# A constant entry in the normalised rows: biases and weight sums inside the products, softmax sums on VectorE

## The chip, the cores and the metric

The kernel runs on one core of a Trainium2 chip. TensorE multiplies into PSUM (8 banks of 512 columns of 32-bit values on 128 partitions), VectorE (DVE) and ScalarE (ACT) read PSUM and the on-chip memory SBUF, GpSimd (POOL) reads SBUF. Each engine works through its own instructions in order and waits on semaphores that the others raise. The metric is device time in microseconds, the median over runs. All values are 32-bit floats, which TensorE multiplies in several passes: one 128x512 product shows as two matmul instructions in the trace.

## The reference, cut to what matters

The reference is a four-layer network on x of 32 graphs x 256 nodes x 128 features; each layer adds a graph part and a feed-forward part, each on the layer-normalised x. The change touches the feed-forward of layers 0 and 1, which begin and end alike ("slices"):

```
xn = (x - mean) / sqrt(var + 1e-5)
fx = xn @ W_fx + b_fx                      # 8 heads x 64
xm = xn @ W_x + b_x                        # 8 heads x 64
sw = softmax((xm @ W_slice + b_slice) / temperature, axis=-1)     # 64 slices per head
snorm = sw.sum(tokens)
st = einsum('bhnc,bhng->bhgc', fx, sw) / (snorm + 1e-5)[..., None]
out_slice = mix(st)     # layer 0: a two-way state-space scan; layer 1: attention among the 64 slices
out = einsum('bhgc,bhng->bhnc', out_slice, sw) @ W_out + b_out
x = x + out
```

The slice tokens can be computed as (sum over tokens of sw times xn) times W_fx, plus snorm times b_fx. That is how the kernel does it, before and after.

## The kernel before

One core does all eight stages one after the other. In the two stages concerned, `stage_l0_ffn` (L971) and `stage_l1_ffn` (L707), a step handles a pair of graphs, 512 tokens in four tiles of 128 (`G4 = 4`), and there are 16 steps. Everything is written out: each engine has its own list of instructions, ordered by hand, with counted semaphores between them. The parts of step n = i + 1 that lead to the slice tokens are interleaved with the mixing part of step i, so that in iteration i each engine alternates between both.

The leading part, by helper function:

- `slices_norm_vector`, `slices_norm_pool`, `slices_scale_vector` normalise the four tiles into `xn_all` (L488); `slices_turn_tensor` transposes them through bank 2 (L510), and ScalarE copies them out (L518).
- `logits_tensor` (L530, L532): one product with the folded weights `wc` for a tile into bank t % 2, and a second one that adds the bias row `bc` by a matrix `row0` whose first row is ones. Tiles 2 and 3 wait for the exponentials of tiles 0 and 1, whose banks they take.
- `largest_vector` (L540) finds the negated maximum per head; `exponentials_scalar` (L551) issues eight exponentials of 64 columns, one per head, each with its accumulator output (the row sum), which the trace shows as a second instruction, ACTIVATION_READ_ACCUMULATOR.
- `normalise_vector` (L563, L565): reciprocal of the sums, product with the exponentials.
- `token_sums_tensor` (L574): xn times sw for one graph of the pair; ScalarE copies it to `tt` (L583). The first token sum needs tiles 0 and 1, the second one tiles 2 and 3.
- `weight_sums_tensor` (L592): per head, tile and graph a product of sw with one column of ones, which gives `snorm` in bank 1; `weight_sums_vector` (L603 to L607) adds the epsilon, copies, inverts, and scales the bias `bfx` by `snorm`.
- `slice_tokens_tensor` (L617): `tt` times `wfx`, per head, into bank 2; `slice_tokens_vector` (L627, L630) adds the scaled bias and divides.
- `turned_weights_tensor` (L642) transposes sw of a tile through bank t % 2, ScalarE copies it out (L650). Tile 1 uses bank 1 and waits until `snorm` has been read.

The mixing part, in layer 0: the slice tokens are transposed (L1113) and projected (L1120 for the time steps, L1131, L1138); VectorE turns the time steps through a softplus (L1316 to L1339), GpSimd and VectorE spread them into decays (L1089, L1339), VectorE does a short convolution (L1347, L1353) and, after ScalarE's tanh (L1279), the streams (L1362 to L1372). `weighted` multiplies decays and streams (L1377 to L1392, the last of what the scan needs is L1388); the scan is `scanned` (L1172); then gating, transposes (L1179) and a projection (L1187), the output projection (L663), the product with the turned weights (L684), and the sum onto x (L701). In layer 1: query, key and value (L767, L770), scores (L779), VectorE's masks and maxima (L903, L908), ScalarE's exponentials with accumulators (L852), the normalisation (L913, L915), the transposes (L786), the product with the values (L795), then L663, L684 and L701 as in layer 0.

The order on TensorE in one iteration of layer 0 is: L1113, logits of tile 0, L1120, L1131, logits 1, L1138, logits 2, decays L1147, logits 3, decays, first token sum, streams out (L1155 to L1163), second token sum, weight sums, scan, slice tokens, turned weights, L1179, L1187, L510, L663, L684. In layer 1: L758, logits 0, L767, L770, logits 1, L779, logits 2, first token sum, logits 3, L786, second token sum, L795, weight sums, slice tokens, L663, turned weights, L684, L510.

## Time and profile before

| what | value |
|---|---|
| median of 3 runs | 6595.73 us (6592.1 to 6596.86) |
| the profiled execution, its own time | 6598.52 us |
| span of its trace | 6596.6 us |
| TensorE busy with matmuls | 4868.7 us (74%) |
| VectorE busy | 3811.8 us (58%) |
| ScalarE busy | 1997.6 us (30%) |
| GpSimd busy | 727.1 us (11%) |

The shares are averages over eight stages with different limits. A timeline row gives start, duration, engine, line and operation, output and inputs, shapes and the number of merged instructions; in brackets stands how long the engine was idle before it and what ended that. "Granted clock" (PEclk) is the part of TensorE's full clock of 2.4 GHz that it was given; it has two levels, 1.00 and 0.50, and a value between them means that the stretch holds both.

### The profile page before, as it was taken

The page shows a single profiled execution, that of the slowest core. Times are in us where ns is not written, and L with a number is a line of the kernel's source. Part 1 is how long each engine was busy: PE and PEld are TensorE (multiplying, and loading weights), DVE is VectorE, ACT ScalarE, POOL GpSimd, SP SyncE. Part 2 cuts the span into 40 slices and gives each one's busy share as a digit, 9 for nine tenths or more (in the row PEclk, how much of TensorE's full clock was granted, in tenths as well). Part 3 has the DMA queues.
Part 4 walks back from the last instruction along what each step waited for, and adds up shares of the span by engine and source line. Part 5 has one row for each costly group of instructions (what it writes and reads, how often), then busy time and mean ns, then how long its engine had stood idle before and what let it go on. Part 6 is the DMA issues. An engine that isn't in the chain of part 4 may idle for free. (4 is left out here: it accounts for less than half of the span.)

```text
span 6596.6 us, 92575 instructions
## 1 busy us (share of the span) xinstructions
PE 4868.7 (74%) x28238; PEld 3723.7 (56%) x28238; DVE 3811.8 (58%) x18446; ACT 1997.6 (30%) x6005; POOL 727.1 (11%) x957
## 2 busy tenths in 40 slices
PE   5777688898778888799888888888888010168485
PEld 4666466676655665688676666665555010146464
DVE  3333344545434444455687888787878999735223
ACT  2333233333224455355422222232322000013132
POOL 0000000000010000000011111100001000017332
PEclk7555688888798889899998999899989555599798
DMA  1000000000000000100000000000000000001356
GB/s 30 0 0 0 29 1 1 1 1 1 2 7 2 1 1 1 41 1 1 1 1 1 1 1 1 1 1 1 1 1 1 0 0 0 2 4 47 109 167 187
DMA packets 84824, 107.56 MB, mean 16 GB/s; under 512 B 13064, under 2 KB 64912, under 8 KB 84368
## 3 DMA queue, kind: packets, MB, share of 16 engines
q1 hardware_dynamic: 75152, 82.89, 4.3%
q0 software_dynamic: 9216, 19.19, 0.8%
q8 instruction: 212, 3.47, 0.2%
q14 instruction: 244, 2.00, 0.1%
HBM read 78.68 MB, written 23.37 MB: 15 GB/s over the span
## 5 line engine op out<-in xcount | busy, mean ns | idle before, releaser
L1953 PE MATMUL PS<-xnT,l2f_w 128*128 128x512 f32 x1024 | 557.7, 671 | 0.0
L1958 PE MATMUL PS<-l2f_w,l2f_hT 128*128 128x128 f32 x4096 | 539.4, 288 | 7.0 <-DVE l2f_acc L2109 7.0
L2027 ACT ACTIVATE l2f_hT<-PS,l2f_b 128x512 f32<-128x512 f32 x512 | 351.5, 687 | 570.0 <-PE PS L1953 548.7
L1958 PEld LDWEIGHTS PS<-l2f_w,l2f_hT 128*128 128x128 f32 x4096 | 500.1, 200 | 7.4 <-issue 7.4
L2908 POOL TENSOR_TENSOR hh_scalars<-hh_scalars,hh_half 128x1 f32<-128x1 f32 x256 | 169.9, 664 | 1464.7 <-DVE hh_scalars L2919 1464.7
L1662 PE MATMUL PS<-l2g_hT,l2g_wih 128*128 128x128 f32 (+3 forms) x1152 | 304.6, 417 | 11.8 <-DVE l2g_hT L1798 11.8
L1953 PEld LDWEIGHTS PS<-xnT,l2f_w 128*128 128x128 f32 x1024 | 191.5, 208 | 140.0 <-issue 140.0
L301 PE MATMUL PS<-l0g_v,l0g_pT 128*128 128x32 f32 x1024 | 221.7, 391 | 47.6 <-issue 35.2
L301 PEld LDWEIGHTS PS<-l0g_v,l0g_pT 128*128 128x128 f32 x1024 | 215.1, 319 | 71.0 <-issue 71.0
L1662 PEld LDWEIGHTS PS<-l2g_hT,l2g_wih 128*128 128x128 f32 x1152 | 219.8, 197 | 62.6 <-DVE l2g_hT L1798 19.8
L1718 ACT ACTIVATE l2g_gates<-PS,l2g_bias 128x128 f32<-128x128 f32 (+3 forms) x576 | 202.6, 424 | 156.0 <-PE PS L1668 119.7
L2882 PEld LDWEIGHTS PS<-ident,hh_v 128*128 128x128 f32 x768 | 114.6, 202 | 215.6 <-DVE hh_v L2935 202.0
L2882 PE MATMUL PS<-ident,hh_v 128*128 128x128 f32 x768 | 151.0, 308 | 97.5 <-DVE hh_v L2935 96.9
L2893 PEld LDWEIGHTS PS<-hh_v,hh_a 128*128 128x128 f32 x1280 | 180.0, 198 | 68.7 <-ACT hh_v_row L2901 60.1
L2641 ACT ACTIVATE l3f_hT<-PS,l3f_pk 128x256 f32<-128x256 f32 x284 | 117.4, 471 | 326.2 <-PE PS L2607 324.0
L551 ACT ACTIVATE l0f_sw<-PS,l0f_mx 128x64 f32<-128x64 f32 x512 | 153.0, 330 | 190.8 <-DVE l0f_mx L540 190.8
L2872 PEld LDWEIGHTS PS<-hh_xe 128*128 128x128 f32 x768 | 113.2, 201 | 165.7 <-issue 89.7
L2901 ACT ACTIVATE hh_v_row<-PS 128x256 f32<-128x256 f32 (+1 forms) x256 | 84.2, 329 | 399.5 <-PE PS L2882 399.5
L2893 PE MATMUL PS<-hh_v,hh_a 128*128 128x1 f32 x1280 | 176.7, 249 | 35.3 <-ACT hh_v_row L2901 25.5
L2903 ACT ACTIVATE hh_p_row<-PS,hh_scalars 128x256 f32<-128x256 f32 (+1 forms) x256 | 107.8, 421 | 309.7 <-DVE hh_scalars L2965 309.7
L3618 PE MATMUL PS<-ident,eb_z 128*128 128x128 f32 x4 | 1.1, 428 | 264.8 <-PEq L3055 264.8
L2887 PE MATMUL PS<-hh_a,hh_v 128*128 128x256 f32 (+1 forms) x768 | 192.6, 362 | 0.0
(679 smaller groups left out, 11997.3 us busy)
## 6 DMA issues: line engine op xcount, KB each, us to landing
l3f_pk<-L_ffn_pack_dram SPq DMA_DIRECT2D x71, 580.0 KB, 4.0
l3f_xs<-routed_rows SPq DMA_DIRECT2D x71, 132.0 KB, 2.2
l3f_yb<-routed_y SPq DMA_DIRECT2D x32, 256.0 KB, 4.4
l2f_w<-L_ffn_W_dram SPq DMA_DIRECT2D x16, 256.0 KB
out_dram<-x_resident SPq DMA_DIRECT2D x16, 256.0 KB, 4.4
l0f_inw<-L_ffn_hy_in_w_T_dram SPq DMA_DIRECT2D x1, 2336.0 KB, 8.6
routed_y<-l3f_y,l3f_slot POOLq DMA_INDIRECT x142, 3.6
routed_rows<-l3f_rows,l3f_at POOLq DMA_INDIRECT x128, 2.3
```

Of the source, the lines that this page charges most:

```text
L301: last = nc.tensor.matmul(PS[:, 2, h * DH:(h + 1) * DH], pT[:, h * NT + j, :], v[:, (u // NT) * NT + j, h * DH:(h + 1) * DH], start=(j == ...
L551: last = nc.scalar.activation(a.sw[:, t, h * G:(h + 1) * G], PS[:, t % 2, h * G:(h + 1) * G], ACT.Exp, bias=a.mx[:, t % 2, h:h + 1], accum ...
L1662: ins = nc.tensor.matmul(out(g), wih[:, p - 1, g, :], windows(src, p, t), start=(t == 0 or g % 2 == 0), stop=(t == 0))
L1718: nc.scalar.activation(gates[:, c, g, 0:size], PS[:, 3 * c + bank, at:at + size], ACT.Tanh if g == 2 else ACT.Sigmoid, bias=bias[:, 0, p - ...
L1953: nc.tensor.matmul(PS[:, 2 + k, :], w1[:, e, k * PT:(k + 1) * PT], core.xnT[:, :], start=True, stop=True).then_inc(s["h_psum"], 1)
L1958: last = nc.tensor.matmul(PS[:, e_bank(e), t * PT:(t + 1) * PT], hT[:, e % 2, k, t * PT:(t + 1) * PT], w2[:, e, k, :], start=(k == 0), sto ...
L2027: nc.scalar.activation(hT[:, e % 2, k, :], PS[:, 2 + k, :], ACT.Gelu, bias=b1[:, e, k:k + 1]).then_inc(s["gelu_done"], 1)
L2641: nc.scalar.activation(hT[:, g % 2, k, :], PS[:, 2 + 2 * (g % 2) + k // 2, (k % 2) * GROUP:(k % 2 + 1) * GROUP], ACT.Gelu, bias=b1(g, k)). ...
L2882: last = nc.tensor.matmul(PS[:, self.small, t * PT:(t + 1) * PT], self.vb[:, t:t + 1].to_broadcast([PT, PT]), self.core.ident[:, :], start ...
L2887: last = nc.tensor.matmul(PS[:, self.wide, c0:N], self.vb[:, t:t + 1].to_broadcast([PT, PT]), self.A[:, t, c0:N], start=(t == tiles[0]), s ...
L2893: last = nc.tensor.matmul(PS[:, self.small, N + 2 + t:N + 3 + t], self.A[:, j, t * PT:(t + 1) * PT], self.vb[:, j:j + 1], start=(j == tile ...
L2908: self.core.nc.gpsimd.tensor_tensor(self.sc[:, 2:3], self.sc[:, 0:1], self.half[:, :], ALU.pow)\
```

## The change

The last of the 128 features of the normalised rows is no longer stored: the rows of layer normalisation sum to zero over the features, so the last one is minus the sum of the others. Its place holds the constant 1 (written once, `memset` of `xn_all[..., D - 1]`; `slices_scale_vector` now writes 127 features). The weights are folded for this once per stage: the last row of `wc` and of `wfx` is subtracted from all rows, and the bias is put in its place. A new block does that with two 128x512 products that spread the last row over all partitions, and four VectorE operations.

With this the bias product of the logits (L532) is gone. `wfx` gets a 65th column per head that picks the constant entry, so that the slice-token products also give the weight sums; `weight_sums_tensor`, `weight_sums_vector` and the scaled bias are gone. The slice tokens take 4 x 65 columns in each of banks 1 and 2, and tile 1 of the turned weights, which uses bank 1, waits for `st_ready`, as does `slices_turn_tensor`. `slice_tokens_vector` now adds the epsilon, inverts and multiplies, all after the slice-token products.

The exponentials of L551 and L852 have no accumulator output any more. VectorE sums each tile with a `tensor_reduce` ahead of the reciprocal: four a step in each layer, and two more in layer 1's attention. ScalarE no longer waits for `rsum_done`.

```diff
 def logits_tensor(core, pe, s, a, n, t):
     nc.tensor.matmul(PS[:, t % 2, :], core.xnT_all[:, n % 2, t * PT:(t + 1) * PT],
-                     a.wc[:, :, :].rearrange("p h g -> p (h g)"), start=True, stop=False)
-    nc.tensor.matmul(PS[:, t % 2, :], a.row0[:, :], a.bc[:, :, :].rearrange("p h g -> p (h g)"),
-                     start=False, stop=True).then_inc(s["logits_psum"], 1)
+                     a.wc[:, :, :].rearrange("p h g -> p (h g)"), start=True, stop=True).then_inc(s["logits_psum"], 1)
...
 def exponentials_scalar(core, act, s, a, n, t):
     act.wait_ge(s["max_done"], G4 * n + t + 1)
-    if G4 * n + t >= 2:
-        act.wait_ge(s["rsum_done"], G4 * n + t - 1)
     for h in range(H8):
         last = nc.scalar.activation(a.sw[:, t, h * G:(h + 1) * G], PS[:, t % 2, h * G:(h + 1) * G], ACT.Exp,
-                                    bias=a.mx[:, t % 2, h:h + 1], accum_out=a.sm[:, t % 2, h:h + 1])
+                                    bias=a.mx[:, t % 2, h:h + 1])
...
 def normalise_vector(core, dve, s, a, n, t):
+    nc.vector.tensor_reduce(a.sm[:, t % 2, :], sw, AX.X, ALU.add).then_inc(s["sum_done"], 1)
+    dve.wait_ge(s["sum_done"], G4 * n + t + 1)
     nc.vector.reciprocal(a.rsum[:, t % 2, :], a.sm[:, t % 2, :]).then_inc(s["rsum_done"], 1)
...
-def weight_sums_tensor(core, pe, s, a, n):
-def weight_sums_vector(core, dve, s, a, n):
...
 def slice_tokens_tensor(core, pe, s, a, n):
         for h in range(H8):
-            last = nc.tensor.matmul(PS[64 * b:64 * b + 64, 2, h * C:(h + 1) * C], a.tt[:, b, h * G:(h + 1) * G],
-                                    a.wfx[:, h * C:(h + 1) * C], start=True, stop=True)
+            at = (h % half) * (C + 1)
+            last = nc.tensor.matmul(PS[64 * b:64 * b + 64, 1 + h // half, at:at + C + 1], a.tt[:, b, h * G:(h + 1) * G],
+                                    a.wfx[:, h, :], start=True, stop=True)
...
 def slice_tokens_vector(core, dve, s, a, n):
     dve.wait_ge(s["st_psum"], n + 1)
-    dve.wait_ge(s["bfx_scaled"], n + 1)
-    nc.vector.tensor_tensor(a.sc[:, :], a.sc[:, :], PS[:, 2, :], ALU.add).then_inc(s["st_sum"], 1)
+    nc.vector.tensor_scalar(by_bank(a.snorm[:, 0, :]), sums[:, :, :, C], 1e-5, None, ALU.add).then_inc(s["snorm_eps"], 1)
+    nc.vector.reciprocal(a.snorm[:, 1, :], a.snorm[:, 0, :]).then_inc(s["rnorm_done"], 1)
+    nc.vector.tensor_tensor(a.st[:, :].rearrange("p (k h c) -> p k h c", k=2, h=half), sums[:, :, :, 0:C],
+                            by_bank(a.snorm[:, 1, :]).unsqueeze(3).to_broadcast([PT, 2, half, C]), ALU.mult)\
+        .then_inc(s["st_ready"], 1)
...
 def turned_weights_tensor(core, pe, s, a, n, t):
     if t == 1:
-        pe.wait_ge(s["snorm_eps"], 2 * (n + 1))
+        pe.wait_ge(s["st_ready"], n + 1)
```

## Rows read from the trace of the kernel before

**Rows 1.** Tile views of the slice tokens: min/median/max ns, first and last start.

```profile
L630 DVE TENSOR_TENSOR l0f_st<-l0f_scaled,l0f_snorm x16: 691/692/694, 759.6 to 1732.3; 128x512 f32<-128x512 f32 x16
...
L630 DVE TENSOR_TENSOR l1f_st<-l1f_scaled,l1f_snorm x16: 691/691/692, 2023.1 to 2625.8; 128x512 f32<-128x512 f32 x16
```

**Rows 2.** Timeline of TensorE in layer 0: one step, another's weight sums, the last scan.

```profile
1183.94 3.78 PE L574 MATMUL PS<-l0f_sw,xn 128*128 128x512 f32 x4 [2.44 <-DVE l0f_sw L565]
1187.65 6.59 PE L592 MATMUL PS<-ones,l0f_sw 128*64 128x1 f32 x64
1194.16 7.09 PE L1172 MATMUL PS<-l0f_xdt,l0f_decay 128*128 128x64 f32 x32
1201.18 3.31 PE L617 MATMUL PS<-l0f_wfx,l0f_tt 128*64 128x64 f32 x32
...
1208.87 3.84 PE L1187 MATMUL PS<-l0f_ygT,l0f_how 128*128 128x128 f32 x32 [0.74 <-ACT l0f_ygT L1301]
...
1219.83 0.60 PE L1113 MATMUL PS<-ident,l0f_st 128*128 128x128 f32 x4
...
1221.13 1.02 PE L532 MATMUL PS<-l0f_bc,l0f_row 128*128 128x512 f32 x2
...
1240.13 1.93 PE L530 MATMUL PS<-l0f_wc,xnT 128*128 128x512 f32 x2 [2.84 <-ACT l0f_sw L551]
...
1317.79 3.78 PE L574 MATMUL PS<-l0f_sw,xn 128*128 128x512 f32 x4 [2.52 <-DVE l0f_sw L565]
1321.50 4.01 PE L592 MATMUL PS<-ones,l0f_sw 128*64 128x1 f32 x64
1325.44 4.79 PE L1172 MATMUL PS<-l0f_xdt,l0f_decay 128*128 128x64 f32 x22
...
1768.69 7.06 PE L1172 MATMUL PS<-l0f_xdt,l0f_decay 128*128 128x64 f32 x32 [4.13 <-DVE l0f_decay L1388]
```

**Rows 3.** Stretches: length, busy time and count per engine, granted clock, DMA.

```profile
2309.02:2328.98 19.96, 14.49 (x62) 7.48 (x61) 11.87 (x24) 15.90 (x86) 0.00 (x0) 1.00 0.00 0
2335.60:2340.60 5.00, 5.00 (x58) 4.88 (x57) 1.00 (x4) 0.00 (x0) 0.00 (x0) 0.54 0.00 0
1187.65:1194.10 6.45, 6.45 (x65) 6.45 (x64) 1.15 (x2) 0.60 (x1) 0.00 (x0) 0.50 0.00 0
1194.20:1201.20 7.00, 7.00 (x34) 6.88 (x33) 1.60 (x5) 0.00 (x0) 0.00 (x0) 0.50 0.01 2
1208.90:1213.00 4.10, 4.10 (x36) 4.01 (x36) 0.00 (x0) 0.26 (x1) 0.00 (x0) 1.00 0.00 0
```

**Rows 4.** Timeline of VectorE and GpSimd in layer 0.

```profile
1185.84 2.36 DVE L1388 TENSOR_TENSOR l0f_decay<-l0f_decay,l0f_gm 128x1024 f32<-128x1024 f32 x2
...
1194.33 0.17 DVE L603 TENSOR_SCALAR l0f_snorm<-PS 128x8 f32<-128x8 f32 x1 [5.53 <-issue]
...
1228.79 2.94 POOL L1089 TENSOR_TENSOR l0f_spread<-l0f_above,l0f_av 128x1024 f32<-128x1024 f32 x1 [24.41 <-DVE l0f_av L1337]
...
1230.12 2.16 DVE L565 TENSOR_TENSOR l0f_sw<-l0f_sw,l0f_rsum 128x512 f32<-128x512 f32 x1
...
1250.46 0.20 DVE L563 RECIPROCAL l0f_rsum<-l0f_sm 128x8 f32<-128x8 f32 x1 [0.65 <-ACT l0f_sw L551]
```

**Rows 5.** Groups by line, layer 0: busy us, mean ns, idle before.

```profile
L540 DVE TENSOR_REDUCE l0f_mx<-PS 128x8 f32<-128x512 f32 x64 | 42.6, 683 | 26.9 <-PE PS L532 26.4
```

**Rows 6.** Timeline of ScalarE: a tile's exponentials; activations without accumulators, layer 2.

```profile
745.03 0.31 ACT L551 ACTIVATE l0f_sw<-PS,l0f_mx 128x64 f32<-128x64 f32 x1 [1.60 <-DVE l0f_mx L540]
...
747.27 0.24 ACT L551 ACTIVATION_READ_ACCUMULATOR l0f_sw<-PS,l0f_mx 128x1 f32 x1
...
2938.66 1.14 ACT L1718 ACTIVATE l2g_gates<-PS,l2g_bias 128x128 f32<-128x128 f32 x4 [3.10 <-PE PS L1668]
```

**Rows 7.** Timeline of TensorE in layer 1, one step.

```profile
2321.02 1.98 PE L574 MATMUL PS<-l1f_sw,xn 128*128 128x512 f32 x4 [1.83 <-DVE l1f_sw L565]
...
2328.98 3.63 PE L574 MATMUL PS<-l1f_sw,xn 128*128 128x512 f32 x4 [3.39 <-DVE l1f_sw L565]
...
2333.47 4.13 PE L592 MATMUL PS<-ones,l1f_sw 128*64 128x1 f32 x61
...
2340.60 3.03 PE L663 MATMUL PS<-l1f_wout,l1f_osT 64*64 64x128 f32 x32
```

More of the change, by code:

```diff
@@ L460, in _ @@
                         ps = PS[:, 2 + odd, 0:KK * G].rearrange("p (k g) -> p k g", k=KK)
-                        link(nc.vector.tensor_tensor(self.bc[:, odd:H8:2, :], ps,
+                        link(nc.vector.tensor_tensor(bc[:, odd:H8:2, :], ps,
                                                      bs[:, :].unsqueeze(1).to_broadcast([PT, KK, G]), ALU.add))
-                        link(nc.vector.tensor_tensor(self.bc[:, odd:H8:2, :], self.bc[:, odd:H8:2, :], tinv,
-                                                     ALU.mult))
+                        link(nc.vector.tensor_tensor(bc[:, odd:H8:2, :], bc[:, odd:H8:2, :], tinv, ALU.mult))
+            with nc.Block() as block:
+                @block.tensor
+                def _(pe):
+                    for bank, x in ((0, self.wc), (1, raw)):
+                        last = nc.tensor.matmul(PS[:, bank, :], last_row.to_broadcast([PT, PT]),
+                                                x[:, :, :].rearrange("p h g -> p (h g)"), start=True, stop=True)
+                    last.then_inc(folded, 1)
+                @block.vector
+                def _(dve):
+                    link = Chain(dve, chain)
+                    link.n = 6
+                    dve.wait_ge(folded, 2)
+                    for bank, out, x, bias in ((0, self.wc[:, :, :], self.wc, bc), (1, self.wfx[:, :, 0:C], raw, bfx)):
+                        link(nc.vector.tensor_tensor(out, x[:, :, :], by_head(PS[:, bank, :]), ALU.subtract))
+                        link(nc.vector.scalar_tensor_tensor(out=out, in0=bias[:, :, :], scalar=last_row, in1=out,
+                                                            op0=ALU.mult, op1=ALU.add))
 def slices_norm_vector(core, dve, s, n):
@@ L506, in slices_turn_tensor @@
     if n:
-        pe.wait_ge(s["st_sum"], n)
+        pe.wait_ge(s["st_ready"], n)
     for t in range(G4):
@@ L583, in token_sums_scalar @@
     nc.scalar.activation(a.tt[:, b, :], PS[:, 2 - 2 * b, :], ACT.Copy).then_inc(s["tt_ready"], 1)
-def weight_sums_tensor(core, pe, s, a, n):
-    nc, PS = core.nc, core.PS
-    for b in range(PAIR):
-        for h in range(H8):
-            for j in range(NT):
-                last = nc.tensor.matmul(PS[64 * b:64 * b + 64, 1, h:h + 1], a.sw[:, NT * b + j, h * G:(h + 1) * G],
-                                        core.ones[:, 0:1], start=(j == 0), stop=(j == NT - 1))
-    last.then_inc(s["snorm_psum"], 1)
-def weight_sums_vector(core, dve, s, a, n):
-    nc, PS = core.nc, core.PS
-    dve.wait_ge(s["snorm_psum"], n + 1)
-    if n:
-        dve.wait_ge(s["st_ready"], n)
-    nc.vector.tensor_scalar(a.snorm[:, 0, :], PS[:, 1, 0:H8], 1e-5, None, ALU.add).then_inc(s["snorm_eps"], 1)
-    nc.vector.tensor_copy(a.snorm[:, 2, :], PS[:, 1, 0:H8]).then_inc(s["snorm_eps"], 1)
-    dve.wait_ge(s["snorm_eps"], 2 * (n + 1))
-    nc.vector.reciprocal(a.snorm[:, 1, :], a.snorm[:, 0, :]).then_inc(s["rnorm_done"], 1)
-    nc.vector.tensor_tensor(a.sc[:, :].rearrange("p (h g) -> p h g", h=H8), a.bfx[:, :].rearrange("p (h g) -> p h g", h=H8),
-                            a.snorm[:, 2, :].unsqueeze(2).to_broadcast([PT, H8, C]), ALU.mult).then_inc(s["bfx_scaled"], 1)
 def slice_tokens_tensor(core, pe, s, a, n):
     nc, PS = core.nc, core.PS
+    half = H8 // 2
     for b in range(PAIR):
@@ L912, in attention @@
                     dve.wait_ge(s["sc_exp"], 2 * i + odd + 1)
+                    nc.vector.tensor_reduce(half(1, odd), at[:, odd, :, :], AX.X, ALU.add).then_inc(s["sc_sum"], 1)
+                    dve.wait_ge(s["sc_sum"], 2 * i + odd + 1)
                     nc.vector.reciprocal(half(2, odd), half(1, odd)).then_inc(s["sc_rsum"], 1)
@@ L1437, in _ @@
                     weighted(i)
-                    if more:
-                        weight_sums_vector(core, dve, s, a, n)
                     biased_vector(core, dve, s, a, i)
```

48 lines of the change are left out of this document (22 added, 26 removed).

## The prediction

> **What bounds the kernel now.** I read four views: the tile view of the slice tokens for the length of a step, the timeline of TensorE and VectorE over one step of each stage, the granted clock by stretches, and the groups by line for durations. The tile view shows that the last VectorE operation on the slice tokens (L630) repeats 15 times from 759.6 to 1732.3 us in layer 0 and from 2023.1 to 2625.8 us in layer 1 [rows 1]: 64.85 and 40.18 us a step. These two loops are 1575 us of the span, and the change touches little else.
>
> In layer 0 TensorE works through its queue nearly without a pause. The rows to see are those after the second token sum (L574, 1183.94): 64 weight-sum matmuls with one column each (L592, 6.59 us), then the scan (L1172) at 1194.16 [rows 2]. The scan's last operand is VectorE's product L1388, which began its pair at 1185.84 and was done at 1188.20, and VectorE then idles 5.53 us until the weight sums are there [rows 4]. So the scan waits 6 us for nothing but L592. Everything behind it in the step (gating, projection, return, the next slice tokens) follows from the scan. The same rows also show pauses of 2.44 us (before L574) and 2.84 us (before L530, 1240.13): there TensorE waits for VectorE and ScalarE, and matmul time saved ahead of such a pause is not saved.
>
> In layer 1 the pauses before the two token sums are 1.83 and 3.39 us, and after the second one TensorE runs L592, L617 and L663 in a row to 2343.6 [rows 7]. In the 19.96 us up to the second token sum VectorE is busy 11.87 us [rows 3].
>
> TensorE's granted clock belongs to the picture. During L592 and the scan in layer 0 it is 0.50 (1.2 GHz), during the projection L1187 it is 1.00 (2.4 GHz); in layer 1 the stretch of late L592 and L617 has 0.54 [rows 3]. In a step where L592 took only 4.01 us, and in the last step, where there is no L592, the scan still needed 7 us (7.06 in the last) [rows 2].
>
> **The change, part by part. ScalarE.** Eight exponentials with their accumulator reads start at 745.03 and the last read ends at 747.51 [rows 6]: 2.48 us, 0.29 us from start to start (0.31 and 0.24 long, 7 spacings). Without the reads: the nearest row without an accumulator is L1718, four 128x128 activations with a bias in 1.14 us, first 0.37, so 0.257 from start to start [rows 6]. Half the columns cannot cost more; the bounds are 0.13 (all of it scales) and 0.29 (reading was free). I take 0.20, as 64 columns fewer save about 0.05: 7 x 0.20 + 0.33 = 1.73 us, 0.75 less a tile, and about 0.9 less for the eight 128x128 exponentials of the attention in layer 1.
>
> The Trainium skill (ScalarE: Activation LUTs, What ACT_TABLE_LOAD costs) gives 280 ns + 0.833 ns an element with a pointer bias, less 93 ns of overlap back to back. That is an estimate of 0.24 us for 64 columns and 0.29 for the 128 of L1718, where the trace has 0.257, so I stay with the row; by the page each tile would save 0.4 us instead of 0.75, and the sum below would be some 9 us smaller.
>
> **VectorE.** Each tile gains a 128x512 reduction. L540 is the same shape, 0.683 us [rows 5]; with the step to the reciprocal 0.72. The bounds are 0.6 (it overlaps its neighbour) and 0.75. That is four a step in layer 0 and six in layer 1. Removed are the scaled bias (L607) and its sum (L627), one copy, and what remains is a small add, a reciprocal and one product, 1.1 us in all, now all behind the slice-token matmuls.
>
> **TensorE.** Removed per step: 64 matmuls of L592 and the bias pair of L532 for each of four tiles (1.02 us a pair [rows 2], 0.86 of it queue time). The 65th column in L617 costs nothing that a row could show: 32 matmuls at 0.10 us each, 2% wider. New: tile 1's transposes (L642) wait for the slice tokens, because their sums now lie in bank 1.
>
> **Layer 0, one step.** (a) From the turned slice tokens (L1113, 1219.83) to the next second token sum. L532 out of the way and a shorter first exponential bring the time-step exponential, which is queued behind it on ScalarE, 0.86 + 0.75 = 1.6 us forward, and with it the softplus chain on VectorE. The first normalisation gains a reduction there, but its product already takes 2.16 us instead of 0.69 because it lasts until GpSimd's 2.94 us product L1089 ends (1228.79 to 1231.73) [rows 4]; the reduction fits under that wait. What hides it is L1089; without that cover it costs 0.7 to 0.9. So the convolution starts 1.6 us earlier. Two exponential tiles stand between it and VectorE's streams: -1.5. Then the fourth maximum, a normalisation, the next statistics and the last normalisation. VectorE idled 0.65 us there for the exponentials [rows 4]; now it works through, and two reductions cost 1.44 - 0.65 = 0.8. Sum: -1.6 - 1.5 + 0.8 = -2.3.
>
> The Trainium skill (SBUF — State Buffer, Who interferes with whom) says that a reduction never contends with GpSimd while a two-input product does. The 2.16 us agree for the product; no row here shows the reduction. Were it to wait as well, the gain would shrink by at most 0.9 us x 15 = 14 us.
>
> (b) L592 goes: the scan began 10.22 us after the second token sum where L592 took 6.59 (9 of 15 steps) and 7.65 where it took 4.01 (6 of 15) [rows 2]. Now the scan waits for L1388, which ends about 4.3 us after the token sum's start, as it did at 1188.2 [rows 4]. -5.9 and -3.3, mean -4.9. (c) From the scan's start to L1187 it is 14.71 us now [rows 2]. Walked anew: scan 7.0, L617 2.9, tile 0 of the turned weights 0.5, tile 1's wait for add, reciprocal and product (0.2 + 0.23 + 0.69 less tile 0) 0.7, three tiles with their copies 1.7, the gated rows' transposes 0.5 and their copy 0.7: 14.0. I take -0.5. I leave the scan at 7 us, since both kinds of step without a slow L592 before it show that [rows 2]. Layer 0: -2.3 - 4.9 - 0.5 = -7.7, x 15 = **-116 us**.
>
> **Layer 1, one step.** Up to the second token sum VectorE takes six reductions, 4.3 us, into 8.1 us of idle [rows 3, 5]. Walking its queue: first maximum 0.86 earlier, attention scores 1.1 earlier, the second normalisation 0.45 earlier (11.5 us after L758 instead of 12.0). TensorE, done with its third logits at 7.4 instead of 10.0 on the same count, now pauses 4.1 us instead of 1.83. Pauses of 2.44 and 3.39 us were followed by four matmuls in 3.78 and 3.63 us, the one of 1.83 by 1.98 [rows 2, 7]; so I expect 3.7. That pushes the fourth maximum 0.6 later, and two more reductions bring the second token sum to 20.7 instead of 19.96: +0.7. Behind it L592 goes, 4.1 us (2333.47 to L617, whose 32 take 3.0 of the 7.1 up to 2340.60) [rows 7]. Tile 1 of the turned weights waits until VectorE has copied the projection (0.7), added, inverted and multiplied (1.2); of these 1.9 us tile 0 and the copies hide 0.7: +1.2. Sum -2.2; with L617 and L663 at full clock, which L592's low clock takes from them now [rows 3], another -1 each, -4.2. Between them, no row tells how they run without L592: -3.2 x 15 = **-48 us**.
>
> **Set-up and first round.** A new block per layer: two 128x512 products in four passes at the low clock, 3.8 us as L574 [rows 2], four VectorE passes of 0.7, a barrier: +7. The first round of each layer loses one L592 (4.0 to 6.6 us) and one bias pair (1.0, or twice that at the low clock) [rows 2] and gains tile 1's wait: -5.5. Together 2 x 1.5 = +3. The normalised rows shrink from 128 to 127 elements, under 1%, nothing to see.
>
> **Sum.** 6598.5 (the profiled execution) - 116 - 48 + 3 = 6437.5; that execution was 2.8 us above the median of the runs shown, so **6435**.
>
> **Rivals.** *The clock comes back* (0.22): with L592 gone the scan, L617 and L663 run at full speed. Up to 3.5 us of the scan, 1 more in layer 1: 6435 - 52 - 15 = 6368; half of it, 6400. For: those stretches are at half only after L592 or a pause. Against: the scan's 7.06 without L592 [rows 2]. The Trainium skill (TensorE: Matmul & The Clock Gate, Part 1) says the throttled state is the default and activity releases it; by that rule L592's thin matmuls hold the clock down, which fits layer 1's 0.54 but not the last scan.
>
> *VectorE becomes the bound* (0.20): the reductions are nowhere covered, the exponentials save nothing (0.29 stays), layer 1 gains 1 us a step. 6435 + 14 (L1089 covers nothing) + 22 (two exponential tiles of 0.75) + 33 (2.2 in layer 1) = 6504.
>
> *Slower* (0.04): TensorE, now pausing longer, stays at 1.2 GHz from L1187 to the pause at 1237.3, 28 us at 1.00 today [rows 2, 3]. Each microsecond there doubles; up to +420 us, 6855. It decides from (161 + 13) / 15 = 12 us of stretch a step. Against: L1187 reaches 1.00 today straight out of a 20 us low stretch.
>
> *No change* (0.03): L592 filled a pause that something else then fills, 6590. Against: L1388's end 6 us before the scan.
>
> **Chances and range.** Forecast 0.51, with its own range 6400 to 6475. For 8 in 10 I take in the clock rival's far end and the VectorE rival: **6365 to 6507**. A measurement of this kernel tells 0.2% (13 us) from no change. Faster 0.93, same 0.03, slower 0.04.
>
> **What would show it.** The scan starts within 1 us of L1388's end; layer 0's step is 57 us, layer 1's 37; exponentials start 0.20 apart; the pause before the first token sum of layer 1 is about 4 us and the sum after it takes 3.7; a pause of 0.7 (layer 0) and 1.2 to 1.5 us (layer 1) stands before tile 1's transposes. Wrong would be: the scan's clock, a reduction far from 0.7 us, or a pause before the second token sum of layer 0 that grows past 5 us.

## The result, and the profile after

The changed kernel takes 6414.40 us (median of 4 runs, 6406.04 to 6437.63) beside 6596.30 us of the kernel before on the same chip (4 runs, 6592.10 to 6604.54): a ratio of 0.9728, 95% interval 0.9701 to 0.9756. The forecast was 6435 us. The profiled execution is the 6437.63 us one, with a span of 6435.8 us; a second profile of the same kernel, taken later, is of 6412.08 us, and the difference between the two turns out to matter.

The tile view of the slice tokens answers to [rows 1] (the last VectorE operation on them is now L629):

```profile
L629 DVE TENSOR_TENSOR l0f_st<-PS,l0f_snorm x16: 691/691/693, 762.1 to 1622.6; 128x512 f32<-128x512 f32 x16
...
L629 DVE TENSOR_TENSOR l1f_st<-PS,l1f_snorm x16: 691/691/692, 1912.1 to 2469.4; 128x512 f32<-128x512 f32 x16
```

First to last start, divided by 15, is the step: 57.37 us in layer 0 (64.85 before) and 37.15 in layer 1 (40.18). That is 112 and 45 us. The set-up of layer 0 costs 2.5 us (first start 762.1, before 759.6), the stretch between the two loops is 1.3 us shorter (289.5, before 290.8), and what follows layer 1 is 4.4 us shorter (3966.4, before 3970.8). Together 160.8 us, the difference of the spans.

One step of layer 0 on TensorE's timeline, to be laid beside [rows 2]:

```profile
1058.34 0.60 PE L1110 MATMUL PS<-ident,l0f_st 128*128 128x128 f32 x4
...
1076.30 1.14 PE L549 MATMUL PS<-l0f_wc,xnT 128*128 128x512 f32 x2 [2.99 <-ACT l0f_sw L566]
1078.03 3.75 PE L1144 MATMUL PS<-l0f_spread,l0f_below 128*128 128x512 f32 x4 [0.59 <-ACT l0f_decay L1269]
...
1087.54 3.65 PE L591 MATMUL PS<-l0f_sw,xn 128*128 128x512 f32 x4 [0.76 <-DVE l0f_sw L582]
1091.95 4.88 PE L1169 MATMUL PS<-l0f_xdt,l0f_decay 128*128 128x64 f32 x32 [0.76 <-DVE l0f_decay L1383]
1096.76 3.36 PE L611 MATMUL PS<-l0f_wfx,l0f_tt 128*64 128x65 f32 x32
1100.05 1.12 PE L642 MATMUL PS<-ident,l0f_sw 128*128 128x128 f32 x4
1101.34 1.17 PE L642 MATMUL PS<-ident,l0f_sw 128*128 128x128 f32 x8 [0.17 <-DVE l0f_st L629]
...
1104.52 3.84 PE L1184 MATMUL PS<-l0f_ygT,l0f_how 128*128 128x128 f32 x32 [0.74 <-ACT l0f_ygT L1296]
```

The weight sums are gone, and the scan (L1169) starts 4.41 us after the second token sum (L591), released by VectorE's product L1383, where it had waited for the queue. The scan is not at 7 us in every step: in this profile 9 of 15 take 4.7 to 6.4 us, the others 7.06. (The pause of 0.76 us before L591 is that of the step shown; over the 15 steps it is 0.7 to 2.9 us.) On VectorE, ScalarE and GpSimd the same step shows what [rows 4] and [rows 6] show of before:

```profile
1060.56 1.75 ACT L566 ACTIVATE l0f_sw<-PS,l0f_mx 128x64 f32<-128x64 f32 x8 [0.99 <-DVE l0f_mx L557]
...
1065.71 2.93 POOL L1086 TENSOR_TENSOR l0f_spread<-l0f_above,l0f_av 128x1024 f32<-128x1024 f32 x1 [22.89 <-DVE l0f_av L1332]
...
1066.81 0.68 DVE L578 TENSOR_REDUCE l0f_sm<-l0f_sw 128x8 f32<-128x512 f32 x1
...
1067.75 1.43 DVE L582 TENSOR_TENSOR l0f_sw<-l0f_sw,l0f_rsum 128x512 f32<-128x512 f32 x1
...
1089.44 2.36 DVE L1383 TENSOR_TENSOR l0f_decay<-l0f_decay,l0f_gm 128x1024 f32<-128x1024 f32 x2
```

Eight exponentials take 1.75 us (2.48 before). The new reduction L578 runs beside GpSimd's product at its usual 0.68 us; the product L582 behind it is still held until GpSimd is done (1.43 us, ending 0.5 us after it).

Layer 1, against [rows 7], with the granted clock of two stretches from the windows view (the last three numbers are clock, DMA share and GB/s):

```profile
2187.35 3.78 PE L591 MATMUL PS<-l1f_sw,xn 128*128 128x512 f32 x4 [4.13 <-DVE l1f_sw L582]
2190.92 1.92 PE L549 MATMUL PS<-l1f_wc,xnT 128*128 128x512 f32 x2
...
2197.34 3.42 PE L591 MATMUL PS<-l1f_sw,xn 128*128 128x512 f32 x4 [3.27 <-DVE l1f_sw L582]
...
2201.61 1.86 PE L611 MATMUL PS<-l1f_wfx,l1f_tt 128*64 128x65 f32 x32
2203.40 1.97 PE L663 MATMUL PS<-l1f_wout,l1f_osT 64*64 64x128 f32 x32
...
2207.32 1.09 PE L642 MATMUL PS<-ident,l1f_sw 128*128 128x128 f32 x8 [1.37 <-DVE l1f_st L629]
```

```profile
2187.40:2191.00 3.60, 3.60 (x5) 1.53 (x6) 3.42 (x7) 1.96 (x9) 0.00 (x0) 0.50 0.00 0
...
2200.70:2205.00 4.30, 4.30 (x79) 4.23 (x80) 0.46 (x1) 1.66 (x3) 0.00 (x0) 1.00 0.01 4
```

The pause before the first token sum has grown from 1.83 to 4.13 us, and that sum and logits 3 behind it run at 1.2 GHz; in return the slice tokens (L611) and the projection (L663) are at 2.4 GHz, where they had 0.54 before [rows 3].

### The profile page after: what moved, and what is told of

It is laid out like the page before. It is cut to its first block and busy times, and to the rows that moved or that the text cites. A ratio compares the mean times of both kernels' runs of the same rounds, so it can differ in the third digit from the quotient of the medians.

```text
span 6435.8 us, 86738 instructions
## 1 busy us (share of the span) xinstructions
PE 4624.3 (72%) x25942; PEld 3503.7 (54%) x25942; DVE 3872.6 (60%) x18520; ACT 1898.3 (29%) x4853; POOL 726.0 (11%) x957
## 5 line engine op out<-in xcount | busy, mean ns | idle before, releaser
L591 PE MATMUL PS<-l1f_sw,xn 128*128 128x512 f32 x128 | 113.2, 1039 | 116.3 <-DVE l1f_sw L582 116.3
```

The source lines that it names most:

```text
L591: last = nc.tensor.matmul(PS[:, 2 - 2 * b, :], core.xn_all[:, n % 2, NT * b + j, :], a.sw[:, NT * b + j, :], start=(j == 0), stop=(j == NT ...
```

## The experiments

The table holds every kernel that ran. Steps are from the tile view as above. The parts of a step are means over 15 steps of the timeline, from start to start: *turned* is the transposes of the slice tokens (L1110 in layer 0, L758 in layer 1), *sum 1* and *sum 2* the two token sums, *proj* L1184; the scan is its duration. (The parts go from one turning to the next and so count the first and last steps a little differently from the tile view; differences between kernels agree.) The medians come from four measurements, each with the kernel before beside it, to which the ratio refers; changed_again, idle_pair, attn_scalar_warm and best are of one measurement. Runs of one kernel spread by up to 1% (6542.92 to 6605.56 us for the kernel before in one of the four), and what follows layer 1, the same code everywhere, takes 3964 to 3983 us in these profiles; differences below 20 us are therefore read from steps and not from medians.

| kernel | median us | ratio to before [95%] | L0 step | turned to sum 2 | sum 2 to scan | scan | scan to proj | L1 step | turned to sum 1 | turned to sum 2 | sum 2 to turned |
|---|---|---|---|---|---|---|---|---|---|---|---|
| before | 6596.3 | 1 | 64.85 | 31.65 | 9.07 | 7.04 | 13.96 | 40.18 | 12.00 | 19.96 | 20.38 |
| changed | 6414.4 | 0.9728 [0.9701, 0.9756] | 57.37 | 29.19 | 4.41 | 5.91 | 13.60 | 37.15 | 11.73 | 21.65 | 15.71 |
| changed_again | 6403.6 | 0.9721 [0.9669, 0.9773] | 57.15 | 29.21 | 4.41 | 5.70 | 13.37 | 35.93 | 11.73 | 20.66 | 15.48 |
| sums_only | 6597.8 | 1.0015 [0.9995, 1.0034] | 63.52 | 30.07 | 9.68 | 7.09 | 13.60 | 41.83 | 13.44 | 22.38 | 19.61 |
| sums_on_scalar | 6430.0 | 0.9757 [0.9738, 0.9777] | 59.61 | 30.79 | 4.41 | 6.52 | 14.26 | 34.39 | 10.34 | 18.47 | 16.13 |
| mixed_sums | 6404.7 | 0.9713 [0.9695, 0.9731] | 57.34 | 29.19 | 4.41 | 5.86 | 13.59 | 34.39 | 10.33 | 18.47 | 16.13 |
| idle_sums_l0 | 6515.8 | 0.9882 [0.9866, 0.9899] | 63.87 | 29.21 | 10.05 | 7.09 | 14.44 | 35.75 | 11.73 | 20.65 | 15.30 |
| idle_sums_l1 | 6488.7 | 0.9865 [0.9837, 0.9894] | 55.62 | 29.19 | 4.41 | 4.86 | 11.85 | 41.91 | 11.73 | 21.28 | 20.84 |
| idle_pair | 6451.7 | 0.9798 [0.9747, 0.9849] | 57.37 | 30.07 | 4.41 | 5.37 | 12.73 | 38.05 | 13.44 | 23.02 | 15.24 |
| warm_l1 | 6379.9 | 0.9680 [0.9661, 0.9699] | 57.37 | 29.19 | 4.41 | 5.90 | 13.60 | 33.86 | 11.73 | 19.71 | 14.36 |
| warm_l0 | 6384.6 | 0.9688 [0.9672, 0.9704] | 54.99 | 29.21 | 5.69 | 3.68 | 9.92 | 35.93 | 11.73 | 20.66 | 15.48 |
| mixed_warm | 6335.3 | 0.9610 [0.9594, 0.9626] | 54.97 | 29.21 | 5.67 | 3.68 | 9.92 | 32.44 | 10.34 | 18.29 | 14.36 |
| attn_scalar_warm | 6342.6 | 0.9635 [0.9584, 0.9685] | 54.97 | 29.19 | 5.69 | 3.68 | 9.91 | 33.23 | 11.73 | 19.07 | 14.36 |
| best | 6322.8 | 0.9601 [0.9550, 0.9651] | 53.94 | 29.21 | 4.41 | 3.82 | 10.16 | 32.44 | 10.34 | 18.29 | 14.36 |

**One part alone: sums_only.** The kernel before, with the row sums moved to VectorE (ScalarE's wait for `rsum_done` falls away with them) and nothing else.

```diff
 for h in range(H8):
     last = nc.scalar.activation(..., ACT.Exp,
-                                bias=a.mx[:, t % 2, h:h + 1], accum_out=a.sm[:, t % 2, h:h + 1])
+                                bias=a.mx[:, t % 2, h:h + 1])
...
+nc.vector.tensor_reduce(a.sm[:, t % 2, :], sw, AX.X, ALU.add).then_inc(s["sum_done"], 1)
+dve.wait_ge(s["sum_done"], G4 * n + t + 1)
 nc.vector.reciprocal(a.rsum[:, t % 2, :], a.sm[:, t % 2, :]).then_inc(s["rsum_done"], 1)
```

> The kernel before with one part of the change: VectorE sums the softmax rows (slices of both layers, attention of layer 1), ScalarE's accumulators are not read; the weight sums and the bias product on TensorE stay. My theory: layer 0 gains about 1.5 us a step and layer 1 loses about 1 us a step, so 6580 to 6600 us against 6596 us, that is no change by its own; all of the gain of the whole change then comes from the TensorE part. Rival, this part carries a third of the gain or more: 6535 us or less.

6597.81 us, no change that can be told. Layer 0 gains 1.33 us a step (20 us), layer 1 loses 1.65 (25 us). The half of the change that its description names last is worth nothing by itself, and the rival (a third of the gain) falls.

**The same part taken out: sums_on_scalar.** The changed kernel with the accumulators read again in both layers and in the attention, the wait for `rsum_done` back, and no reductions.

> The changed kernel with its row sums taken back to ScalarE's accumulators, in the softmax of the slices of both layers and in the attention of layer 1; VectorE's eight reductions are gone, the folded weights stay. My theory: in layer 0 the chain through the exponentials is 2 x 0.75 us longer by the reads and 2 x 0.7 us shorter by the reductions that VectorE no longer makes in front of the second token sum, and the reads also delay ScalarE's evictions, so a step is 1 to 1.5 us longer than 57.4 us; in layer 1 VectorE loses 6 reductions of 0.7 us, some 4 of which lie ahead of the second token sum, so a step is 1 us shorter than 37.15 us. In sum within 15 us of the changed kernel, 6400 to 6430 us. Rival one, the accumulator reads were a large part of the gain: 40 us or more above the changed kernel, over 6450 us. Rival two, the reductions on VectorE cost what the reads had cost: faster than the changed kernel by 20 us or more, under 6395 us.

6430.0 us, 16 us above the changed kernel's median; by steps layer 0 is 2.2 us longer and layer 1 2.8 us shorter (1.5 against the second profile). The signs are those expected, both sizes larger, and neither rival holds. In layer 0 the second token sum is 1.60 us later than in the changed kernel, nearly the 1.58 us that sums_only gains there; the other 0.66 us of the 2.2 lie behind the scan's start, where the changed kernel itself varies. So the TensorE part of the change has nearly all of the gain without the moved sums: 6430.0 us is 164 us below the 6594.15 us of the kernel before in the same measurement. In layer 1 the shorter queue of VectorE lets the first token sum start 1.39 us earlier.

**Each on its better engine: mixed_sums.** Row sums on VectorE in layer 0, on ScalarE's accumulators in layer 1.

```diff
+    sums = dict(accum_out=a.sm[:, t % 2, h:h + 1]) if a.tag == "l1f" else {}
     last = nc.scalar.activation(..., ACT.Exp,
-                                bias=a.mx[:, t % 2, h:h + 1])
+                                bias=a.mx[:, t % 2, h:h + 1], **sums)
...
+    if a.tag != "l1f":
+        nc.vector.tensor_reduce(a.sm[:, t % 2, :], sw, AX.X, ALU.add).then_inc(s["sum_done"], 1)
```

> The changed kernel with the row sums on VectorE in layer 0 and on ScalarE's accumulators in layer 1 (slices and attention). From the steps of the two kernels that had them all on one engine: 57.4 us in layer 0 and 34.4 us in layer 1, some 41 us below the changed kernel, about 6375 us. Rival, the two layers do not add up (the layer 1 gain of the kernel with all sums on ScalarE came from something else): 6400 us or more.

The steps add up as expected to the hundredth (57.34 and 34.39 us), the time does not: 6404.7 us, where the rival began. More than half of the gap of 30 us is the base: I had counted from the profile with 37.15 us in layer 1, and three other profiles with the changed kernel's code in that layer have 35.75 to 35.93. The rest lies after layer 1, where this execution needed 3983.0 us and those of the changed kernel 3966.4 and 3964.0, with the same code. A gain of 1.5 to 2.8 us a step in layer 1 is thus shown by the trace and not by the median.

**The weight sums put back as idle work: idle_sums_l0 and idle_sums_l1.** 64 products of the form of the removed ones, into unused columns, read by nothing, at the old place in one layer at a time.

```diff
+def idle_sums_tensor(core, pe, s, a, n):
+    for b in range(PAIR):
+        for h in range(H8):
+            for j in range(NT):
+                nc.tensor.matmul(PS[64 * b:64 * b + 64, 1, 300 + h:301 + h],
+                                 a.sw[:, NT * b + j, h * G:(h + 1) * G], core.ones[:, 0:1],
+                                 start=(j == 0), stop=(j == NT - 1))
...
                         token_sums_tensor(core, pe, s, a, n, 1)
+                        idle_sums_tensor(core, pe, s, a, n)
                     scanned(i)
```

> The changed kernel with 64 products of the form of the removed weight sums put back at their old place in layer 0 (between the second token sum and the scan), written to unused columns and read by nothing. Theory, they delay the scan by 4.9 us a step, since the scan needs VectorE's product that ends 4.4 us after the second token sum begins, and nothing else covers them: 74 us, about 6490 us; the scan then takes 7.06 us in all steps, not in half of them, which may add up to 18 us: step of 62 to 63 us in layer 0. Rival, TensorE's queue is not what the scan waits for and most of the sums are covered: less than 3 us a step, under 6460 us.

Layer 0 goes back to 63.87 us a step and the kernel to 6515.75 us, 101 us above the first median of the changed kernel (97 by the steps of layer 0) and more than theory and rival said. The timeline of TensorE:

```profile
1052.86 3.78 PE L591 MATMUL PS<-l0f_sw,xn 128*128 128x512 f32 x4 [2.81 <-DVE l0f_sw L582]
1056.57 6.59 PE L609 MATMUL PS<-ones,l0f_sw 128*64 128x1 f32 x64
1063.09 7.09 PE L1179 MATMUL PS<-l0f_xdt,l0f_decay 128*128 128x64 f32 x32
```

All 15 scans take 7.1 us again (5.91 in the changed kernel), and the scan starts 5.64 us later. So the weight sums cost their own time on the path, and the scan behind them its clock.

> The changed kernel with 64 products of the form of the removed weight sums put back at their old place in layer 1 (between the attended products and the slice tokens); they write to unused columns and nothing reads them. Theory, they cost their own 4.1 us a step and the clock of what follows: slice tokens 1.86 to 3.0 us and the projected products 1.97 to 3.0 us as before the change, 6.3 us a step, 95 us in all, about 6510 us with a step of 43.4 us in layer 1 (less what the later wait for the slice tokens absorbs, 1.4 us a step: 6490 us). Rival, they cost only their own time, the clock after them is as without them: 60 us, about 6475 us, and the slice tokens stay at 1.9 us.

6488.69 us and 41.91 us a step in layer 1, 4.8 above the first and 6.0 above the second profile of the changed kernel. The timeline, and the clock of the first and the second part of the sums and of the slice tokens behind them:

```profile
2208.10 4.48 PE L609 MATMUL PS<-ones,l1f_sw 128*64 128x1 f32 x61
...
2212.72 2.98 PE L621 MATMUL PS<-l1f_wfx,l1f_tt 128*64 128x65 f32 x29
2215.62 2.63 PE L673 MATMUL PS<-l1f_wout,l1f_osT 64*64 64x128 f32 x32
```

```profile
2208.10:2210.20 2.10, 2.10 (x45) 2.10 (x41) 0.00 (x0) 0.60 (x1) 0.00 (x0) 1.00 0.00 0
2210.20:2212.70 2.50, 2.50 (x30) 2.50 (x29) 0.00 (x0) 0.00 (x0) 0.00 (x0) 0.50 0.00 0
2212.70:2215.60 2.90, 2.90 (x34) 2.80 (x32) 0.00 (x0) 0.00 (x0) 0.00 (x0) 0.50 0.00 0
```

In this step 29 of the 32 slice-token products take 2.98 us (all 32 take 1.86 without the sums) and the projection 2.63 (1.97 without): the sums begin at a granted clock of 1.00, it falls to 0.50 while they run, with no pause of TensorE in between, and it is still there in the slice tokens. That is not so in every step: in 11 of 15 the 29 products take 2.9 to 3.0 us, in the other 4 they take 1.68. The theory's 6490 us is met, and the rival (own time only) falls.

**The bias pair put back as idle work: idle_pair.** One more product of the same size ahead of each logits product.

```diff
+    if n:
+        idle_tensor(core, a, n, 4 if t == 3 and a.tag == "l1f" else 2, 1)
     nc.tensor.matmul(PS[:, t % 2, :], core.xnT_all[:, n % 2, t * PT:(t + 1) * PT],
```

> The changed kernel with one more product of 128x128 by 128x512 ahead of each product of the logits from the second item on, in both layers, written to a free bank and read by nothing: it takes the place of the bias product that the change removed. Theory, in layer 0 the two that lie ahead of the exponentials of tile 1 delay these by 0.9 to 1.7 us and the one at logits 3 by 0.9 more or none, and the second token sum with them: 1 to 2.5 us a step; in layer 1 the pauses take most of it, 0 to 1 us a step; in sum 15 to 45 us above the changed kernel, 6430 to 6460 us. Rival, they lie in TensorE's pauses in layer 0 too, and cost nothing: within 10 us of the changed kernel of the same call.

6451.7 us, 48 above the changed kernel measured beside it (changed_again), so the rival falls; but the place was wrong, and the number is met by luck. In layer 0 the second token sum is 0.87 us later and the step is not longer than in the first profile, since the part behind the scan's start is 0.87 us shorter, with shorter scans (5.37 us). The pair also shortens the pause before logits 3 (from 2.99 to 1.38 us), which may be why; it is not shown, because kernels with the changed kernel's code in layer 0 have scans of 4.86 to 5.91 us by themselves. In layer 1 the two pairs ahead of the attention scores delay the first token sum by 1.71 us, and the step is 38.05 us, 0.9 above the first and 2.1 above the second profile of the changed kernel.

**TensorE kept at work: warm_l1 and warm_l0.** Dense products that nothing reads, in the pauses, into free banks. In warm_l1 four before the first and three before the second token sum; in warm_l0 three before logits 3 and two before the scan.

```diff
+def idle_tensor(core, a, n, bank, count):
+    for _ in range(count):
+        nc.tensor.matmul(PS[:, bank, :], core.xnT_all[:, n % 2, 0:PT],
+                         a.wc[:, :, :].rearrange("p h g -> p (h g)"), start=True, stop=True)
...
                         logits_tensor(core, pe, s, a, n, 2)
+                        idle_tensor(core, a, n, 2, 4)
                         token_sums_tensor(core, pe, s, a, n, 0)
...
                     if more:
+                        idle_tensor(core, a, n, 7, 3)
                         token_sums_tensor(core, pe, s, a, n, 1)
```

> The changed kernel with seven products of 128x128 by 128x512 that nothing reads, in the two pauses of TensorE in layer 1: four ahead of the first token sum (pause 4.13 us) and three ahead of the second (3.27 us), each in a free bank. Theory, the pauses lower the granted clock: with them filled the first token sum takes 1.9 us instead of 3.78, logits 3 takes 1.0 instead of 1.9, the second token sum 1.9 instead of 3.4; VectorE gets logits 3 earlier, so the second token sum begins 1.5 to 2 us earlier and a step is 2.5 to 3.5 us shorter than 37.15 us, 40 to 50 us in all, about 6370 us. Rival, the idle products only take up TensorE and the clock does not follow them: 6410 us or more.

6379.86 us and 33.86 us a step, 3.3 less than in the first profile, from which the theory was reckoned (2.1 less than in the second): the theory holds, the rival falls. Both token sums take 1.98 us in all 15 steps. The timeline of layer 1, and the granted clock in the first token sum (1.00, where it was 0.50 in the changed kernel):

```profile
2195.24 3.60 PE L607 MATMUL PS<-l1f_wc,xnT 128*128 128x512 f32 x8
2199.54 1.99 PE L591 MATMUL PS<-l1f_sw,xn 128*128 128x512 f32 x4 [0.70 <-DVE l1f_sw L582]
2201.36 1.02 PE L549 MATMUL PS<-l1f_wc,xnT 128*128 128x512 f32 x2
...
2203.70 2.74 PE L607 MATMUL PS<-l1f_wc,xnT 128*128 128x512 f32 x6
2207.52 1.98 PE L591 MATMUL PS<-l1f_sw,xn 128*128 128x512 f32 x4 [1.08 <-DVE l1f_sw L582]
```

```profile
2199.60:2201.40 1.80, 1.80 (x5) 0.84 (x6) 1.73 (x4) 1.49 (x8) 0.00 (x0) 1.00 0.00 0
```

> The changed kernel with five products of 128x128 by 128x512 that nothing reads in layer 0: three in the pause of 2.99 us ahead of logits 3, two between the second token sum and the scan. Theory, the pause ahead of logits 3 is where the clock of layer 0 falls: with it filled the second pair of decays takes 1.9 us instead of 3.75, the token sums 1.9 instead of 3.2 to 3.6, the scan 4 us in every step, the slice tokens 1.9 instead of 3.4; 3 to 4 us a step off 57.4 us, 45 to 60 us in all, about 6360 us. Rival, VectorE and ScalarE set the stretch and the faster products only lengthen the pauses: 6400 us or more.

6384.57 us and 54.99 us a step, 2.4 less instead of 3 to 4 (and 0.6 less than the 55.62 that idle_sums_l1 reached with the changed kernel's code in this layer). All scans are at 3.68 us. What was missed: logits 3 through the first token sum get faster, but the second token sum cannot start sooner (29.21 us as before, VectorE and ScalarE set it), so a new pause of 3.19 us opens before it, and it runs at 1.2 GHz (3.5 to 3.8 us). The two idle products behind it take 1.88 us at full clock in 5 of 15 steps, the one below among them, and 2.0 to 3.2 us in the others, where the low clock lasts into them:

```profile
1068.67 1.06 PE L1168 MATMUL PS<-l0f_fcd,l0f_xc 128*128 128x8 f32 x8
1072.92 3.46 PE L591 MATMUL PS<-l0f_sw,xn 128*128 128x512 f32 x4 [3.19 <-DVE l0f_sw L582]
1076.21 1.88 PE L607 MATMUL PS<-l0f_wc,xnT 128*128 128x512 f32 x4
1077.93 3.68 PE L1177 MATMUL PS<-l0f_xdt,l0f_decay 128*128 128x64 f32 x32
```

**Both together: mixed_warm, attn_scalar_warm and best.** mixed_warm joins mixed_sums with the idle products of both layers (two and four in layer 1).

> Row sums on VectorE in layer 0 and on ScalarE in layer 1, and idle products in the pauses of both layers: three ahead of logits 3 and two ahead of the scan in layer 0, two ahead of the first and four ahead of the second token sum in layer 1. Theory, layer 0 goes to 54 us a step and layer 1 to 32.5 us: 100 to 120 us below the changed kernel, about 6305 us. Rival, the gains overlap, because in layer 1 the kernel with the sums on ScalarE has its first token sum at full clock already: 6340 us or more.

6335.3 us; layer 1 as expected (32.44 us), layer 0 at the 54.97 us of warm_l0 where I had hoped for 54. The time is between the theory and the rival.

attn_scalar_warm leaves only the attention's sums on ScalarE.

> Idle products in both layers as in the kernel with mixed sums (three and two in layer 0, three and three in layer 1), all row sums of the slices on VectorE, only those of the attention of layer 1 on ScalarE's accumulators. Layer 0 at 55.0 us a step as there. Layer 1: VectorE is rid of the two reductions that delay its largest values of logits 3, and ScalarE's exponentials of the slices stay short; theory, 32.0 to 33.0 us a step, as good as all sums on ScalarE (32.44 us), about 6335 us. Rival, the reductions of tiles 2 and 3 are what counts: 33.9 us as with all sums on VectorE, 6355 us.

33.23 us, between the two theories: of the 1.4 us a step by which all sums on ScalarE beat all on VectorE in a warm layer 1 (33.86 to 32.44), the attention is worth 0.6 (the number of idle products differs, but a pause is left before each token sum in all three).

best adds three idle products in layer 0, in the pause that warm_l0 had opened.

```diff
                     streams_out(i)
                     if more:
+                        idle_tensor(core, a, n, 0, 3)
                         token_sums_tensor(core, pe, s, a, n, 1)
```

> The kernel with mixed sums and idle products in both layers, and three idle products more in layer 0, in the pause of 3.19 us ahead of the second token sum that the earlier ones had opened. Theory, this token sum takes 1.9 us instead of 3.46 and the scan starts when VectorE's product is there, 4.4 us after the token sum's start instead of 5.0 us: 0.6 us a step, 9 us in all, about 6325 us. Rival, the pause ahead of the scan comes back and the scan falls to half clock in some steps, or TensorE is late for the token sum: 6335 us or more.

6322.8 us, 81 us below the changed kernel measured beside it; the step of layer 0 is 53.94 us, 1.0 shorter instead of 0.6: the 5.0 us from token sum to scan had been read in one step, and over 15 steps it was 5.67. The scan starts when VectorE's product is there, and the pauses that are left cost no clock:

```profile
1063.15 2.82 PE L612 MATMUL PS<-l0f_wc,xnT 128*128 128x512 f32 x6
1066.49 1.98 PE L596 MATMUL PS<-l0f_sw,xn 128*128 128x512 f32 x4 [0.52 <-DVE l0f_sw L587]
1068.31 1.88 PE L612 MATMUL PS<-l0f_wc,xnT 128*128 128x512 f32 x4
1070.90 3.76 PE L1182 MATMUL PS<-l0f_xdt,l0f_decay 128*128 128x64 f32 x32 [0.71 <-DVE l0f_decay L1399]
```

```profile
1066.50:1076.40 9.90, 9.19 (x72) 6.84 (x72) 6.82 (x11) 0.86 (x2) 0.00 (x0) 1.00 0.01 2
```

**The changed kernel once more: changed_again.**

> The changed kernel once more, unaltered. The profiled execution of it took 6437.6 us and the others 6406 to 6417 us, and other kernels with the same code in layer 0 or layer 1 had steps of 55.6 us (instead of 57.4) and 35.8 us (instead of 37.15) there. Theory, the clock of the scan in layer 0 and of the first token sum in layer 1 differs from one execution to the next: median 6405 to 6420 us, and steps between 55.6 and 57.4 us and between 35.7 and 37.2 us. Rival, the steps are those of the first profile (57.4 and 37.15 us to 0.1 us) and the difference lies in later stages.

6403.55 us, with 57.15 and 35.93 us a step. In layer 1 the steps now alternate. Two second token sums, one step apart, on the same code and after the same pause:

```profile
2150.12 2.85 PE L591 MATMUL PS<-l1f_sw,xn 128*128 128x512 f32 x4 [3.62 <-DVE l1f_sw L582]
...
2186.91 1.98 PE L591 MATMUL PS<-l1f_sw,xn 128*128 128x512 f32 x4 [3.62 <-DVE l1f_sw L582]
```

In the first profile of the changed kernel all but the first took 3.42 us or close to it. In layer 0 the difference is small here (57.37 and 57.15 us), but idle_sums_l1, with the same code in layer 0, has 55.62 us and 7 of 15 scans at 3.8 us. The theory holds for layer 1 and, with that kernel, for layer 0; the median is 1.5 us below its range.

## Why the prediction was right

**The sum.** The forecast took 161 us off, and the span of the first profile is 160.8 us shorter. That is closer than the working deserves, and in part luck. The profiled execution is the slowest of the four, and the medians of the two measurements, 6414.40 and 6403.55 us, lie 21 and 31 us below 6435: inside the range, but nearer to the 6400 us of the clock rival at half. Over the four executions the time falls as the mean granted clock of the span rises: 0.828 at 6437.63 us, 0.833 at 6417.28, 0.835 at 6411.51 and 0.837 at 6406.04. And 4.4 of the 160.8 us lie after layer 1, in code that the change does not touch. In the parts below, two numbers are those of the first and the second profile.

**Layer 0, (a), turned slice tokens to the second token sum.** Predicted -2.3, measured -2.46 (31.65 to 29.19). The parts, each tested by itself, add up: the bias pair is worth 0.87 (idle_pair; 0.86 in the prediction), the exponentials less the reductions 1.58 (sums_only) or 1.60 (sums_on_scalar; 1.44 in the prediction). Exponentials now start (1.75 - 0.33)/7 = 0.20 us apart, as taken. The Trainium skill (ScalarE: Activation LUTs, What ACT_TABLE_LOAD costs) had led to an estimate of 0.24; the trace has 0.20. L1089 (now L1086) did hide the first reduction: the product behind it ends 0.5 us after GpSimd's, before and after. The Trainium skill (SBUF — State Buffer, Who interferes with whom) says that a reduction does not contend with GpSimd and a two-input product does; the trace agrees, 0.68 us for L578 and 1.43 for L582 beside L1086.

**(b), the scan no longer behind the weight sums.** Predicted -4.9, measured -4.66 (9.07 to 4.41). idle_sums_l0 takes 5.64 us of it back and makes all scans slow again. Put back alone, the sums cost 6.5 us a step, more than the 5.0 that the whole change gained behind (a) (7.48 less 2.46): in the kernel before, 6 of 15 steps had them at 4.01 us, and here they take 6.59 us, at 1.2 GHz, in 14 of 15.

**(c), scan to L1187 (now L1184).** Predicted -0.5, measured -0.36 and -0.59. The sum is met by luck; three of its terms are not right. The 14.71 us taken for the kernel before are one step's; its 15 steps took 13.40 to 14.71, 13.96 on average, so that the walked 14.0 meant no gain at all. The scan was left at 7 us in every step, and it took 5.91 and 5.70 on average. (That the kernel before needed 7 us holds in all its steps: the row of 4.79 us at 1325.44 [rows 2] has 22 of the scan's 32 products, and the whole took 6.92.) And the rest of the walk is too short: the slice tokens took 3.2 to 3.4 us and not 2.9, and the turned weights with their copies 0.3 more than walked, though the pause before tile 1 is 0.17 to 0.64 us and not 0.7. So steps with a scan of 7.06 us need 14.7 us from scan to projection, as in the step read before, and those with a shorter one 12.5 to 14.1 (12.9 on average); the shorter scans, not the walk, give the gain.

**Layer 1.** Predicted -3.2, measured -3.03 and -4.25. The walk of VectorE's queue gave 11.5 us to the first token sum (measured 11.73), a pause of 4.1 us (4.13) and 3.7 us for the sum after it (3.78). The experiments show what is in it: the bias pairs are worth 1.71 us there (idle_pair), the row sums on VectorE cost 1.39 (sums_on_scalar); 12.00 - 1.71 + 1.39 = 11.68. Two terms were mis-sized. I had left half of the clock of L617 and L663 open; it came back whole (15.71 and 15.48 us from the second token sum to the next turning; 20.38 - 2.9 - 2 = 15.5 with both at full clock). And I had not seen that logits 3, right behind the slow first token sum, runs at 1.2 GHz too (1.92 us instead of 1.02): in the first profile that put the second token sum at 21.65 us, not 20.7. In the second profile the low stretch ends earlier, and it is at 20.66.

**Set-up.** Predicted +3, measured +2.5 and -1.3.

**The rivals.** *The clock comes back* was partly right beside the forecast: whole in L617 and L663 of layer 1, in part for the scan, and both medians are nearer to its price at half (6400 us) than to the forecast. That it is the clock, and that it follows what TensorE does before, is shown by warm_l0, warm_l1 and best, which only add work. *VectorE becomes the bound* fell as it was priced: layer 1 gained 3.03 and 4.25 us a step and not 1, L1089 does cover a reduction, and the exponentials start 0.20 apart and not 0.29. Its direction is right for layer 1, where the moved row sums cost 1.4 to 2.8 us a step; but most of that was in the forecast's own walk. *Slower* fell: from L1184 to the pause before logits 3, 25.9 us, the granted clock is 1.00 in each of the 14 steps that have both. *No change* fell; only sums_only, half of the change, does nothing in sum.

The prediction's own remark that the weight sums hold the clock down is borne out in layer 1: in idle_sums_l1 the clock falls while they run, without a pause. The last scan, which was held against it, had no weight sums before it but a pause of 4.13 us [rows 2]; either is followed by the low clock. The Trainium skill (TensorE: Matmul & The Clock Gate, Part 1) says that the throttled state is the default and that the number of slow matmuls differs from run to run of one kernel; on the second point the two executions with 37.15 and 35.93 us agree.

Still open: why one execution keeps the short scans and another the long ones. No run sets that, and a part of 20 us between profiles that lies after layer 1 was not followed.

## What to carry to other kernels

Take thin products off a queue whose next instruction is the bound, and price them twice: by their own time up to the next wait, and by the clock that what follows them gets. Moving a reduction from ScalarE to VectorE is worth as much as the queue that it leaves is on the path and the queue that it joins is not: here a gain of 1.3 to 2.5 us a step in one layer and a loss of 1.4 to 2.8 in the other, with the same code (ahead of the token sums it is 1.6 and 1.4; the rest of the spread lies where the clock's patterns differ); decide it by stage. Where TensorE pauses on the path for others, dense products that nothing reads can pay (82 us between the medians of mixed_sums and best, 80 by their steps, for eight in a step of layer 0 and six in one of layer 1), but each pause that is filled can open another one behind it, so fill that too and look again. Read a baseline as a mean over the steps: twice here (14.71 and 5.0 us) a number from one step stood for a loop.

## What the runs showed of the hardware

- During the 64 products of one column in layer 1 the granted clock fell from 1.00 to 0.50 without any pause, and the slice tokens behind them took 2.9 to 3.0 us for 29 products in 11 of 15 steps (1.86 for all 32 without the sums); behind the idle products of 512 columns that fill most of a pause of 4.13 us, the first token sum took 1.99 us instead of 3.78, at a clock of 1.00.
- The same code after the same pause of 3.62 us took 2.85 us in one step and 1.98 in the next; executions of one code settle into different patterns, worth 1.2 us a step in layer 1 (37.15 and 35.93, one kernel) and 1.75 in layer 0 (57.37 and 55.62, two kernels with the same code there).
- Reading ScalarE's accumulator costs 0.09 us for each activation, at 64 columns (0.29 to 0.20 us from start to start).
